# A two-layer attention kernel: the last g tile's place, the first energies' place, and theta parts on GpSimd

## What was changed

- The first energies start with the second g tile instead of the third (`EARLY` 7 instead of 6, counted with one g tile fewer in the projection loop).
- The eighth g tile leaves the projection loop: its first half is projected ahead of the seventh first-energy block, its second half after the second energies of step 0. Its turn comes in step 1, its split on VectorE too. Of 8 passes whose results nobody reads (`FILL`), 5 stay.
- Of theta's four tiles only the first is split from PSUM as before. The others are copied out of PSUM by ScalarE (two instructions instead of three), and GpSimd makes the high and low parts, which ScalarE and VectorE made.
- The low parts of the far keys are written to their place by VectorE (four instructions of 32 rows) instead of one instruction and four moves on GpSimd; the second rows of the first two far parts come from ScalarE instead of a DMA.
- The bias of g is no longer added to g by ScalarE but goes through the output weights into the output bias, once; the pooled g is turned directly. The shift takes one VectorE instruction fewer, and is turned by an fp32r matmul.
- The order of some waits, turns and row maxima in the loop changes, and two splits of x come earlier in the Gram phase.

```diff
-EARLY = 6
+EARLY = 7
...
-FILL = {0: 2, 1: 3, 2: 3}
+FILL = {1: 3, 2: 2}
...
-X_SPLITS = {19: (0,), 21: (1,), 23: (2,), 27: (3,), 29: (4,), 30: (5,), 31: (6, 7)}
+X_SPLITS = {16: (0,), 18: (1,), 22: (2,), 27: (3,), 29: (4,), 30: (5,), 31: (6, 7)}
...
-    return TL * m + TL + 1 - AHEAD
+    return TL * m + TL + 1 - AHEAD + (m == NT - 1)
...
+        def turned_at(i):
+            return {3: (0,), 5: (1, 2)}.get(i, (PROJECTIONS[i - 1][1],) if i > 5 else ())
...
+            def late_theta(p):
+                rows, pair = theta_rows(p), p // 2
+                pool.wait_ge(theta_out_plain, pair + 1)
+                nc.gpsimd.tensor_scalar(theta4[hi_rows(p), p], theta_plain[rows, pair], 1.0, 1.0, ALU.mult, ALU.mult).then_inc(late_theta_hi, 1)
+                pool.wait_ge(late_theta_hi, p)
+                nc.gpsimd.tensor_tensor(theta4[D:2 * D, p], theta_plain[rows, pair], theta4[hi_rows(p), p], ALU.subtract).then_inc(late_theta_lo, 1)
+                pool.wait_ge(late_theta_lo, p)
...
+            for p in range(1, NT):
+                late_theta(p)
...
-                for rows, part in FAR[FAR_BY_DMA:]:
+            def far_keys_second_rows():
+                for rows, part in FAR:
                     nc.scalar.activation(phi4[D:2 * D, part], keyp[rows], ACT.Identity, bias=key_bias[rows]).then_inc(keys_two, 1)
...
-            def theta_hi(p):
-                act.wait_ge(phi_pool, p // 2 + 1)
-                if p == 0:
-                    act.wait_ge(bias_ev, 1)
-                rows = theta_rows(p)
-                nc.scalar.activation(theta4[hi_rows(p), p], psum[rows, tp_bank(p // 2)], ACT.Identity,
-                                     bias=sm[rows, S_BT:S_BT + 1]).then_inc(th_hi, 1)
+            def first_theta_hi():
+                act.wait_ge(phi_pool, 1)
+                act.wait_ge(bias_ev, 1)
+                rows = theta_rows(0)
+                nc.scalar.activation(theta4[hi_rows(0), 0], psum[rows, tp_bank(0)], ACT.Identity, bias=sm[rows, S_BT:S_BT + 1]).then_inc(th_hi, 1)
+            def theta_out_of_bank(pair):
+                act.wait_ge(phi_pool, pair + 1)
+                rows = slice(2 * D, 3 * D) if pair == 0 else slice(0, 3 * D)
+                nc.scalar.activation(theta_plain[rows, pair], psum[rows, tp_bank(pair)], ACT.Identity,
+                                     bias=sm[rows, S_BT:S_BT + 1]).then_inc(theta_out_plain, 1)
...
-            for i, (kind, p) in enumerate(PROJECTIONS):
-                for e in blocks_at(i - 1):
-                    exponent1(e)
+            for i, (kind, p) in enumerate(PROJECTIONS[:-1]):
+                if (kind, p) != PROJECTIONS[-2]:
+                    for e in blocks_at(i - 1):
+                        exponent1(e)
                 if (kind, p) == ("tp", 0):
                     scaled_w()
-                    theta_hi(0)
+                    first_theta_hi()
                     phi_high(0)
                     phi_second_rows(0)
-                    theta_hi(1)
                 elif (kind, p) == ("tp", 1):
+                    phi_high(1)
                     weight_g_hi()
-                    phi_high(1)
-                    theta_hi(2)
+                    theta_out_of_bank(0)
                     phi_second_rows(1)
                     far_keys_high()
                 else:
                     if (kind, p) == WEIGHT_X_STEP:
                         weight_x_hi()
-                        theta_hi(3)
-                    bias_g(p)
-                if g_at(i - 2) is not None:
-                    turned_g_hi(g_at(i - 2))
+                        far_keys_second_rows()
+                        theta_out_of_bank(1)
+                        output_bias_out()
+                for turned in turned_at(i):
+                    turned_g_hi(turned)
+            exponent1(EARLY - 3)
             shift_row(0)
             turned_g_hi(NC - 2)
-            turned_g_hi(NC - 1)
-            for e in range(EARLY - 1, AHEAD - 1):
-                exponent1(e)
+            exponent1(EARLY - 2)
...
-                if s + AHEAD - 1 < NE:
-                    exponent1(s + AHEAD - 1)
+                if s == 1:
+                    turned_g_hi(NC - 1)
                 if shift_of(s) is not None:
                     shift_row(shift_of(s))
+                if s + AHEAD < NE:
+                    exponent1(s + AHEAD - 1)
+                if s + AHEAD == NE + 1:
+                    exponent1(NE - 1)
...
+                pe.wait_ge(g_raw, p + 1)
+                nc.tensor.transpose(psum[:, g_bank(p), 0:P], graw[:, p % GPRING], ident[:]).then_inc(gt_mm, 1)
...
-                    pe.wait_ge(keys_second, 16 * FAR_BY_DMA)
-                    pe.wait_ge(keys_two, len(FAR) - FAR_BY_DMA)
-                    pe.wait_ge(keys_moved, 2 * len(FAR))
+                    pe.wait_ge(keys_two, len(FAR))
+                    pe.wait_ge(keys_moved, len(FAR))
+                    pe.wait_ge(keys_lo, len(FAR))
...
-                    pe.wait_ge(ex2, 2 * (shift_step(m) + 1))
+                    pe.wait_ge(ex1, TL * m + TL)
...
-                    ins = nc.tensor.transpose(shift_bank(m)[0:2, r * P:(r + 1) * P], shift2[:, r], ident[:])
+                    ins = nc.tensor.matmul(shift_bank(m)[0:2, r * P:(r + 1) * P], shift2[:, r], ident_r[:], start=True, stop=True)
...
+                if s == TL - 1:
+                    pe.wait_ge(gt_lo, NC)
...
+                    if jj == 0 and s + LAG == LAG + 1:
+                        energies1(LAG + AHEAD)
...
-                        pe.wait_ge(th_lo, 2 * b + 2)
+                        pe.wait_ge(theta_out_plain, b + 1)
+                        if b == 0:
+                            pe.wait_ge(th_lo, 1)
...
-                if g_at(i - 2) is not None:
-                    turn_g(g_at(i - 2))
-                if (kind, p) == PROJECTIONS[-1]:
-                    turn_shift(0)
+                    output_bias_product()
+                for turned in turned_at(i):
+                    turn_g(turned)
                 for e in blocks_at(i):
                     energies1(e)
+            turn_shift(0)
+            pe.wait_ge(gt_lo, NC - BANKS_P)
+            project_g(NC - 1, (0,))
             turn_g(NC - 2)
-            turn_g(NC - 1)
-            for e in range(EARLY, AHEAD):
-                energies1(e)
+            energies1(EARLY - 1)
             for s in range(NS + LAG + 2):
                 t, q = divmod(s - LAG, TL)
                 if s < NS:
                     energies2(s)
                 if s == 0:
-                    pe.wait_ge(gt_lo, NC)
+                    project_g(NC - 1, (1,))
+                if s == 1:
+                    turn_g(NC - 1)
+                    pe.wait_ge(gt_lo, NC - 1)
                     pe.wait_ge(wo_done, 1)
                 for _ in range(FILL.get(s, 0)):
-                    nc.tensor.matmul(o_bank(1), woh[:, 0:P], y_t[:, 0, 0], start=True, stop=True)
-                if s + AHEAD < NE and s <= LAG:
+                    nc.tensor.matmul(o_bank(0), woh[:, 0:P], y_t[:, 0, 0], start=True, stop=True)
+                if s < LAG:
                     energies1(s + AHEAD)
                 if s == NS - 2:
                     for h, m in ((0, 0), (0, 1), (1, 0)):
                         x1_last(h, m)
                 if LAG <= s < NS + LAG:
                     attend(s - LAG)
-                if s + AHEAD < NE and s > LAG:
+                if shift_of(s) is not None:
+                    turn_shift(shift_of(s))
+                if s + AHEAD < NE and s > LAG and shift_of(s) is None:
                     energies1(s + AHEAD)
                 if s == NS + LAG - 1:
                     x1_last(1, 1)
-                if shift_of(s) is not None:
-                    turn_shift(shift_of(s))
                 if q == 0 and 1 <= t < NT:
                     convolve(t - 1, 0)
+                if s + AHEAD < NE and s > LAG and shift_of(s) is not None:
+                    energies1(s + AHEAD)
                 if q == 2 and 1 <= t < NT:
                     convolve(t - 1, 1)
...
-                stt(key_l[:], keyp[:], key_bias[:], key_h[:], ALU.add, ALU.subtract).then_inc(keys_lo, 1)
+                for rows, part in FAR:
+                    stt(phi4[2 * D:3 * D, part], keyp[rows], key_bias[rows], key_h[rows], ALU.add, ALU.subtract).then_inc(keys_lo, 1)
...
-                cp(shift_r[:], shift[:]).then_inc(sh_hi, 1)
+                if m >= 1:
+                    dve.wait_ge(sh_mm, m)
+                cp(shift2[:, :, 0], shift[:]).then_inc(sh_hi, 1)
                 dve.wait_ge(sh_hi, m + 1)
-                if m >= 1:
-                    dve.wait_ge(sh_mm, m)
-                cp(shift2[:, :, 0], shift_r[:])
-                tt(shift2[:, :, 1], shift[:], shift_r[:], ALU.subtract).then_inc(sh_two, 1)
+                tt(shift2[:, :, 1], shift[:], shift2[:, :, 0], ALU.subtract).then_inc(sh_two, 1)
...
-            for i, (kind, p) in enumerate(PROJECTIONS):
-                if (kind, p) == PROJECTIONS[-1]:
```

(131 more changed lines are left out.)

5 lines of the change are left out of this document (1 added, 4 removed).

## The program it belongs to

```python
# layer 0: non-local block without softmax, batch norm over (b, h, w), residual; x is (4, 256, 64, 64)
theta_x = einsum('ic,bcn->bni', theta_w, xf) + theta_b
phi_x   = einsum('ic,bcn->bin', phi_w, xf) + phi_b
g_x     = einsum('ic,bcn->bni', g_w, xf) + g_b
y  = einsum('bnm,bmi->bni', einsum('bni,bim->bnm', theta_x, phi_x) / n, g_x)
wy = einsum('ci,bihw->bchw', w_w, y) + w_b
x  = batch_norm(wy) * gamma + beta + x
# layer 1: attention with pooled keys and values, n = 4096 queries, 1024 keys
theta = conv1x1(x, theta_w, theta_b)              # 32 channels
phi   = maxpool2(conv1x1(x, phi_w, phi_b))        # 32 channels
g     = maxpool2(conv1x1(x, g_w, g_b))            # 128 channels
attention = softmax(theta^T phi, axis=-1)
out = conv1x1(g attention^T, out_w, out_b)
return gamma * out + x
```

## The kernel as it stood

| | before |
|---|---|
| time, median of 3 | 181.55 us (180.94 to 199.84) |
| profiled execution, own time | 181.38 us |
| its span, slowest core (all cores) | 179.5 us (178.3 to 179.5) |
| TensorE busy | 169.2 us (94%) |
| VectorE busy | 131.5 us (73%) |
| ScalarE busy | 108.1 us (60%) |
| GpSimd busy | 31.1 us (17%) |

### One profiled run, no edit

One profiled execution on the slowest core, in us unless ns is written; L12 is line 12 of the kernel. 1 busy time (PEld: TensorE's weight loads), 2 busy tenths in 40 slices (PEclk: granted clock), 3 DMA queues, 4 the chain that ended last, 5 costly groups with the idle time before them and its releaser, 6 DMA issues.

```text
span 179.5 us, 2952 instructions; the slowest of 8 cores (178.3 to 179.5 us)
## 1 busy us (share of the span) xinstructions
PE 169.2 (94%) x1096; PEld 144.4 (80%) x1096; DVE 131.5 (73%) x223; ACT 108.1 (60%) x189; POOL 31.1 (17%) x63
## 2 busy tenths in 40 slices
PE   6789999999999989999999998996989999899992
PEld 2689999999999989999884656783568787688992
DVE  1177857746976699779537789998897999767563
ACT  5166555245916694295448396788998976545210
POOL 2000000000000000000020155000545633653400
PEclk9969999999999999999999999999999999999999
DMA  6899999999999999500583011000000001111013
GB/s 131 226 345 322 277 342 345 311 320 274 320 318 331 299 329 284 199 4 0 135 211 121 4 29 38 0 0 2 5 0 2 0 0 62 58 58 58 37 70 131
DMA packets 11807, 26.91 MB, mean 150 GB/s; under 512 B 1488, under 2 KB 3216, under 8 KB 11792
## 3 DMA queue, kind: packets, MB, share of 16 engines
q1 hardware_dynamic: 11792, 26.72, 47.5%
HBM read 24.32 MB, written 2.10 MB: 147 GB/s over the span
## 4 chain that ended last, share of the span: by engine, by line
PE 66%; DVE 22%; DMA 4%; ACT 4%; issue 2%; SPq 0%; DVEq 0%; ACTq 0%
PE psum L702 11%; PE psum L703 8%; PE psum L704 8%; DVE nmax L1305 7%; PE psum L682 5%; PE psum L683 5%; PE psum L684 5%; DVE pT L1322 5%; PE psum L705 4%; DMA in_ring<-in_xT 4%; PE psum L963 3%; PE psum L734 2%; DVE graw L1292 2%; PE psum L812 2%; PE psum L739 2%
## 5 line engine op out<-in xcount | busy, mean ns | idle before, releaser
L702 PE MATMUL psum<-xT 128*128 128x258 f32 x128 | 44.6, 349 | 2.4 <-DVE xT L1164 1.8
L1167 DVE TENSOR_TENSOR xT<-in_ring,xT 128x1024 fp32r<-128x1024 f32 x29 | 35.2, 1222 | 12.3 <-ACT xT L513 12.3
L703 PE MATMUL psum<-xT 128*128 128x258 f32 x128 | 37.1, 290 | 0.0
L704 PE MATMUL psum<-xT 128*128 128x258 f32 x128 | 37.0, 289 | 0.0
L513 ACT CAST xT<-in_ring 128x1024 fp32r<-128x1024 f32 x29 | 30.2, 1052 | 8.1 <-DMA in_ring<-in_xT 8.1
L705 PE MATMUL psum<-xT 128*128 128x130 f32 x128 | 29.3, 229 | 0.0
L702 PEld LDWEIGHTS psum<-xT 128*128 128x128 f32 x128 | 25.2, 197 | 4.3 <-DVE xT L1164 2.0
L452 POOL TENSOR_SCALAR pT<-expT 128x1024 fp32r<-128x1024 f32 x16 | 21.8, 1362 | 37.9 <-ACT expT L620 37.9
L703 PEld LDWEIGHTS psum<-xT 128*128 128x128 f32 x128 | 25.5, 199 | 0.1
L704 PEld LDWEIGHTS psum<-xT 128*128 128x128 f32 x128 | 25.1, 196 | 0.0
L705 PEld LDWEIGHTS psum<-xT 128*128 128x128 f32 x128 | 25.0, 195 | 0.0
(11 more groups left out here) (190 smaller groups left out, 310.7 us busy)
## 6 DMA issues: line engine op xcount, KB each, us to landing
in_ring<-in_xT SPq DMA_DIRECT2D x29, 512.0 KB, 13.2
x_own<-in_x SPq DMA_DIRECT2D x8, 256.0 KB, 13.8
xl<-in_x SPq DMA_DIRECT2D x8, 256.0 KB, 13.0
x_plain<-in_x SPq DMA_DIRECT2D x8, 256.0 KB, 6.5
in_ring<-in_xT SPq DMA_DIRECT2D x6, 256.0 KB, 6.8
out_y<-x_own SPq DMA_DIRECT2D x6, 256.0 KB, 2.5
out_y<-x_own SPq DMA_DIRECT2D x4, 128.0 KB, 2.0
wgtT<-in_wgtT SPq DMA_DIRECT2D x1, 256.0 KB, 12.4
```

The costliest lines, as they stand in the source:

```text
L702: nc.tensor.matmul(gram_bank(b, GRAM_C)[:, 0:SYMW], own[:, 0:P], own[:, 0:SYMW], start=first, stop=last)
L703: nc.tensor.matmul(gram_bank(b, GRAM_A)[:, 0:SYMW], low[:, 0:P], own[:, 0:SYMW], start=first, stop=False)
L704: nc.tensor.matmul(gram_bank(b, GRAM_B)[:, 0:SYMW], low[:, P:2 * P], own[:, 0:SYMW], start=first, stop=last)
L1167: tt(xT_lo(n), xt_in[:, n % XRING], xT_hi(n), ALU.subtract).then_inc(tr_lo, 1)
```

## On the chip

Change in run time: +5.2%.

The changed kernel takes 190.72 us (190.39 to 191.11) against 181.56 us: a ratio of 1.0517, 95% interval 1.0482 to 1.0553. It is 9.2 us slower, where 179.3 us and a range of 177.2 to 181.0 were predicted. The ratio compares the means of the fast executions; one of the kernel before, 199.84 us, was in a slower state of the chip and is left out of it.

What follows compares the result with a forecast made beforehand. The prediction took VectorE to set the pace between 105 and 135 us, at 1.93 us per g tile. Its terms, 1.5 + 0.9 - 0.5 + 0.3 = 2.2 us off 181.55, gave 179.3 us, range 177.2 to 181.0.

Steps and rivals of the forecast that it cites:

- the Gram phase was put at "nothing": Gram phase, ahead of the 105 to 135 us stretch: the change was claimed to save or cost nothing there.
- The turned order of waits may save another few tenths: Order of waits: a possible further saving, entered in the sum as 0.3 us.
- The second energies start about 2 us earlier: Start of the loop: second energies forecast near 122.8 us instead of 124.82.
- the part ahead of the first energies: Up to the first energies: they start about 1.5 us earlier, being one g tile sooner, with theta and key-low work removed.
- the part from there to the second energies: First to second energies: 0.9 us gained by the eighth tile's pooling and split leaving, 0.5 lost to splits bunching before the shift.
- the named rival: Block 4's theta parts late, added loop work in VectorE's saturated stretch: 3.9 us cost against 2.2 gain, 183.3 us; no separate chance.
- TensorE was to break even: In the loop: half the eighth tile, three passes of 0.23 us, replaces three unused passes at the same price.
- VectorE to have idle time for 0.9 us more: In the loop: VectorE gets 0.9 us more work, but had idle time before 135 us.
- The forecast gain of 2.2 us: Whole kernel: the summed saving off 181.55 us, giving 179.3 us.

## Looking back

### Why the prediction was wrong

- **The main cause: the Gram phase was put at "nothing".** The prediction placed the whole change between 105 and 135 us and set the cost of the earlier x splits to zero, without a reason. The Gram phase goes through x in 32 chunks; ScalarE and VectorE split each chunk for TensorE, and between them the tiles of x that later stages need. In the kernel before, ScalarE splits the first tile of x behind chunk 19, and the second behind chunk 21; the change put them behind chunks 16 and 18 (and a third behind 22 instead of 23), while SyncE still issues the loads of these tiles behind the loads of chunks 20 and 22. So ScalarE, whose order is fixed, stood 6.49 us for a load that landed at 48.16 us, and with it all later chunk splits; TensorE ran out of chunks for 5.5 us, and the phase ended 7.0 us later. Moving only these splits in the kernel before made it 188.65 us against 181.37, 7.3 us slower; putting them back in the changed kernel gave 184.35 us against 190.72, 6.4 us faster. The wait could have been estimated from the kernel before: its first load of x is issued from 32.4 us on, its profile gives these loads a median of 13.8 us to landing, which makes 46.2 us, and ScalarE is ready for the new place at 42.0 us: an estimate of some 4 us of waiting. The step that failed is this term put at nothing: the split's new place was not held against its load.
- **The second cause: "The turned order of waits may save another few tenths".** It cost 4.0 us. The shift is now turned in the PSUM slot of the first energies, so TensorE has to put the tenth and the fourteenth block of first energies behind a shift's row, and VectorE waits 1.5 and 1.1 us for them. For three steps behind the first of these waits, GpSimd's high part starts shortly ahead of VectorE's low part, which grows from 1.22 to as much as 1.88 us. With the x splits and TensorE's order put back the kernel took 180.34 us; with the x splits alone put back, 184.35 us. The Trainium skill says, in SBUF — State Buffer, section SBUF: two separate sides, that a VectorE instruction with two SBUF inputs and a GpSimd instruction that reads SBUF contend for a shared port pair, and that the one that starts first holds it throughout. These traces agree: whichever of the two began second was the longer one, 1.80 instead of 1.22 us on VectorE, 1.47 instead of 1.05 on GpSimd.
- **"The second energies start about 2 us earlier."** The sum is right, measured from the end of the Gram phase: 27.85 us instead of 30.06, 2.2 less. But two misses in it offset each other, which is luck: the part ahead of the first energies was sized 1.5 us and measured 1.1 (15.56 us instead of 16.66), and the part from there to the second energies was sized 0.4 (0.9 less 0.5) and measured 1.1 too (12.29 us instead of 13.40). GpSimd's theta parts took 0.61 and 1.27 us each and were done at 122.1 us, and no first energies waited for them, so that half of the named rival, theta parts late for the fifth block of queries, did not happen. Its other half, added work in VectorE's full stretch of the loop, came in part, as the next point says.
- **In the loop, TensorE was to break even and VectorE to have idle time for 0.9 us more.** Mis-sized. With the old order of the loop put back, and the last g tile's pieces in it, the loop took 51.4 us instead of 50.3, so 1.1 of the 2.2 us went back. One cost of these pieces is shown: VectorE waits 1.19 us for ScalarE's copy of that tile, which stands behind ScalarE's exponentials, while a low part that is ready stands behind it. Putting that split behind the low part, in the changed loop, gave 2.0 us (182.37 against 184.35). That the pieces make all of the 1.1 us was not tested.
- **The sum.** With the x splits and TensorE's order put back, the rest of the change is a small gain: 180.34 us, ratio 0.9937 with an interval of 0.9898 to 0.9976. The forecast gain of 2.2 us would have been about double of that without either of the two losses.
- **What stays open:** how much of the Gram phase's 7.0 us is the clock. On the slowest core chunk 17's sixteen Gram passes took 3.71 us (51.67 to 55.38) at 0.50, against 1.90 in the kernel before (46.37 to 48.27); with the products behind them the next chunk starts 8.0 us late (57.10 against 49.08), 5.5 of it idle time. About 1 us of that is caught up by the end of the phase. Most of the 7.0 us is not the clock: on a core of the changed kernel whose clock stayed at 1.00 the last Gram product began at 99.4 us, against 93.6 to 94.8 on the cores of the kernel before, at least 4.6 us later. The slowest core ended 2.4 us behind that core (101.75), and its x split began 1.7 us later (48.2 against 46.5); that would leave some 0.7 us for the clock, an estimate from these four numbers. A run with passes to fill the idle time kept the clock from 0.50, but it stood at 0.81 for longer and the time did not fall (191.05 us).

### What to carry to other kernels

An engine with a fixed order that is given a step earlier waits where it used not to, if what feeds that step has kept its place: hold each moved reader against the place of its load in the queue and the time to landing that the page of the profile gives, also where the change's words don't mention it. In a loop where two engines share a port, the order in which they come to it decides who pays; look at which one starts first in each step, not only at how busy they are. A PSUM slot lent to a second user orders its two users, and the one that fed the bottleneck can end up behind.

### What the runs showed of the hardware

- After 5.5 us without work in the Gram phase the granted clock of TensorE came back at 0.50, the lower of its two levels (1.2 of 2.4 GHz), on the slowest core for some 5 us of work; on one core, with a wait of 3.0 us at that place, it stayed at 1.00, and on another it fell to 0.51 after 1.9 us.
- With 44 matmul passes added into that idle time, all eight cores fell to 0.81 between 50 and 53 us, the four of one die until 57 to 58 us and the four of the other until 66 to 68 us. The Trainium skill has, in TensorE: Matmul & The Clock Gate, section Seeing it yourself, a limiter that takes a whole die to 13/16 (0.8125); the granted clock of 0.81 agrees, by dies. In other stretches in which all eight cores ran matmuls without a gap, as for all 12.00 us from 64 to 76 us in the changed kernel, the clock was 1.00.
- A low part of 1.22 us on VectorE came to 1.80 to 1.91 us when it began some 0.2 to 0.3 us behind GpSimd's high part: 0.6 to 0.7 us more, where 0.7 to 0.8 of GpSimd's 1.05 us were left. A copy of 128x4 on VectorE came to 1.04 us instead of 0.17 when it began 0.03 us behind it.
